# Attention on one core: which of two queues copies which keys and queries

## The chip, the cores and the metric

The kernel runs on one core of a Trainium2 chip. The metric is the device time of one execution in microseconds (us). Five engines run their own instruction streams and meet at semaphores: TensorE (PE, its weight loads shown as PEld), VectorE (DVE), ScalarE (ACT), GpSimd (POOL) and SyncE (SP). Transfers are issued by SyncE and by GpSimd, each on a queue of its own, and are carried out by 16 DMA engines that the queues share.

## The reference

Eight batches of 1024 rows with 256 features pass through a graph layer and an attention layer; each is added to its input and normalized.

```python
x = _layernorm(x + (adj @ x) @ weight + bias)            # first layer
q, k, v = (x @ W + b for W, b in (q, k, v))               # 8 heads of 32 features
scores = q @ k.T / sqrt(32) + (1 - adj) * -1e9
out = softmax(scores) @ v @ Wo + bo
x = _layernorm(x + out)
```

## The kernel before, in words

The first layer takes all eight batches one after the other; its code is not touched. The second layer, `layer_norm_2`, goes through the batches again. A batch has a front and then its attention.

The front turns the batch's rows, projects queries and keys in eight units (two groups of four heads, two halves of the columns, queries and keys; `project_qk`, line 1000) and projects the values (line 1009). Every product is computed in a split form, with a high and a low part of each operand. ScalarE writes the high part of a projected unit (`qk_high`, line 748), VectorE the low part (`qk_low`, line 840). VectorE counts the finished units in the semaphore `qk_lo_ready`. The results lie in a staging tile, for the first group in the second half of `probsT`: 32 partitions for each of four heads.

The attention has 64 steps, one for each head and each tile of 128 queries. A score (line 1040) is one product over 96 partitions: the queries stand there as high, low, high and the keys as high, high, low, so the three terms of the split product are summed by one matmul. That layout is made by copies from the staging tile into `q_parts` and `k_parts`. `place_head` issues three of them for one head's queries or keys, each 32 partitions by 4 KB, 128 KB in all. So the first group needs 24 copies, and the first four steps of a batch need one head each: step i waits for all six copies of head i (`wait_placed`). Step i also waits for the exponentials of step i - 2 (line 796), which follow the masking of the scores on VectorE (line 874). After the first two scores of a batch TensorE projects the last two units of queries and keys; from the third step on it turns the probabilities back (line 1065).

Two engines issue the copies. `pool_copies` lists those of the first group that are GpSimd's: the keys of heads 1, 2 and 3. SyncE issues the rest in the order queries 0, keys 0, queries 1, queries 2, queries 3. It waits for the third finished unit before the queries of head 0 and for the fourth before the keys of head 0; GpSimd waits for the fourth unit. The second group's copies are all SyncE's, head by head.

Behind the copies, GpSimd normalizes the batch before (line 728), and SyncE waits for that, stores its result (line 660), issues the second group and loads what the next batch needs (lines 656 and 653).

Batches 0 to 6 run in a hardware loop on TensorE, ScalarE and VectorE: the body is the attention of one batch followed by the front of the next. So the front of batch 0 stands ahead of the loop, the jump back to the body's start falls between the front and the attention of batches 1 to 6, and batch 7's attention stands behind the loop.

Of the kernel before, what the change touches and what calls it, by code (L numbers as in the profile page):

```python
# [39 lines left out]
def build(nc, x, adj, weights, biases, out):  # L40
# [11 lines left out]
    with ExitStack() as whole:  # L52
# [3 lines left out]
        def sem(ctx, name):  # L56
# [24 lines left out]
        layer_norm_1(nc, sb, sem, x, adj, weights, biases, x1_dram, shared,  # L81
                     (B, N, D, NT, DC, HALVES, TPH, GROUPS, SCALE))
        layer_norm_2(nc, sb, sem, x1_dram, out, shared, (B, N, D, NT, DC, HALVES, TPH, HD, HG, GROUPS))


# [373 lines left out]
def layer_norm_2(nc, sb, sem, x1_dram, out, shared, sizes):  # L459
    B, N, D, NT, DC, HALVES, TPH, HD, HG, GROUPS = sizes  # L460
# [20 lines left out]
    with ExitStack() as ctx:  # L481
# [63 lines left out]
        def rows(dram, b):  # L545
            return dram[b].rearrange("(t p) d -> p t d", p=P)

        def staged(g, which):

            if g == 0:  # L550
                return probsT[:, 1, 2 * which * N:2 * (which + 1) * N].rearrange("p (w n) -> p w n", w=2)
            return x1[:].rearrange("p (w t) d -> p w (t d)", w=2) if which else q1_staged[:]
# [54 lines left out]
        late_low = {0: (QF - 3,), 1: (QF - 2, QF - 1)}  # L607


        pool_copies = [(1, 1), (2, 1), (3, 1)]  # L610

        def wait_placed(engine, head, batches):

            by_pool = sum(PARTS for hd, which in pool_copies if hd == head)
            for semaphore, copies in ((parts_placed[head], 2 * PARTS - by_pool), (placed_by_pool[head], by_pool)):
                if copies:
                    engine.wait_ge(semaphore, 16 * copies * batches)

        def place_head(queue, g, hh, which):

            parts, order = ((q_parts, (0, 1, 0)), (k_parts, (0, 0, 1)))[which]
            for r, part in enumerate(order):
                queue.dma_start(parts[r * HD:(r + 1) * HD, HG * g + hh, :].bitcast(F32),  # L623
                                staged(g, which)[hh * HD:(hh + 1) * HD, part, :]) \
                     .then_inc((placed_by_pool if g == 0 and (hh, which) in pool_copies else parts_placed)
                               [HG * g + hh], 16)
# [3 lines left out]
        def at(b, per, n):  # L630

            assert n > 0
            return b * per + n
# [3 lines left out]
        @block.sync  # L637
        def _(sp):
            def place(b, g):

                for hh in range(HG):
                    for which in range(2):
                        if hh == 0:

                            sp.wait_ge(qk_lo_ready, at(b, QF, 4 * g + 3 + which))
                        if g or (hh, which) not in pool_copies:
                            place_head(sp, g, hh, which)

            def load_x1(b):

                for head in range(HG, HEADS):
                    wait_placed(sp, head, b)
                sp.dma_start(x1[:], rows(x1_dram, b)).then_inc(x1_loaded, 16)

            def residual(b):
                sp.dma_start(h[:], rows(x1_dram, b)).then_inc(res_loaded, 16)

            def result(b):
                sp.wait_ge(normed, b + 1)
                sp.dma_start(rows(out, b), h[:]).then_inc(stored, 16)  # L660

            def batch(b, last):

                place(b + 1, 0)
                result(b)
                place(b + 1, 1)
                sp.wait_ge(stored, 16 * b + 16)
                residual(b + 1)
                if not last:
                    load_x1(b + 2)  # L670

            sp.wait_ge(x1_stored, 16 * B)
            residual(0)
            place(0, 0)
            place(0, 1)
            load_x1(1)
            with sp.Fori(0, B - 2) as b:
                batch(b, False)
            batch(B - 2, True)
            sp.wait_ge(normed, B)  # L680
            sp.dma_start(rows(out, B - 1)[:, 0:POOL_SHARE], h[:, 0:POOL_SHARE]).then_inc(stored, 16)
            sp.wait_ge(normed_by_dve, 1)
            sp.dma_start(rows(out, B - 1)[:, POOL_SHARE:NT], h[:, POOL_SHARE:NT]).then_inc(stored, 16)
            sp.wait_ge(stored, 16 * (B + 1))
# [477 lines left out]
```

## Time and profile before

| | |
|---|---|
| median of three runs | 1539.06 us (1538.66 to 1542.21) |
| profiled execution | 1539.64 us, its span 1537.5 us |
| TensorE busy | 1465.2 us (95%) |
| VectorE busy | 1160.6 us (75%) |
| ScalarE busy | 1096.5 us (71%) |
| GpSimd busy | 295.9 us (19%) |
| mean granted TensorE clock | 0.989 of full speed |

The span runs from the first to the last instruction of the profiled execution; its own time is 2.1 us longer. Busy shares are of the span. In the rows below, L623 is line 623 of the kernel, "SPq" an instruction that SyncE's queue issues, and a bracket at the end of a row gives the idle time of the engine before it and what ended it ("issue" means nothing that the profile shows).

### The profile page before, as it was taken

To read this page: it belongs to the slowest core of one execution; us is meant where nothing else is said; L and a number is where in the kernel's file an instruction comes from. 1 tells how busy PE (TensorE), PEld (TensorE's weight loads), DVE (VectorE), ACT (ScalarE), POOL (GpSimd) and SP (SyncE) were. 2 spreads that over 40 slices of the span, in tenths; PEclk is the share of its full clock that TensorE was granted. 3 is DMA by queue.
4 is the path that set the end of the run, shared out by engine and by line. 5 is a ranking of instruction groups with operands and counts; after the bars stand their busy time and mean duration, and the time that the engine had idled before them with its cause. 6 is when DMAs were issued, how large, how long until landed. Compare 5 with 4: busy or idle time off the path is not lost.

```text
span 1537.5 us, 43307 instructions
## 1 busy us (share of the span) xinstructions
PE 1465.2 (95%) x15936; PEld 1227.1 (80%) x15936; DVE 1160.6 (75%) x2420; ACT 1096.5 (71%) x2008; POOL 295.9 (19%) x429
## 2 busy tenths in 40 slices
PE   7999997999989999999899989999999999999996
PEld 6888886788878887888788868887788778887885
DVE  5544345788778887888688868886888688878886
ACT  4221211798779876998599859985998599868985
POOL 5232430121122112211220122102211211022111
PEclk9999999999999999999999999999999999999998
DMA  6112223700081007200630054004500360026000
GB/s 209 56 55 75 89 82 94 180 2 3 2 206 44 2 2 180 71 2 3 161 90 2 2 136 114 2 3 113 137 2 2 77 173 2 3 50 172 2 2 29
DMA packets 64710, 101.08 MB, mean 66 GB/s; under 512 B 7536, under 2 KB 50160, under 8 KB 64496
## 3 DMA queue, kind: packets, MB, share of 16 engines
q1 hardware_dynamic: 61040, 88.76, 21.4%
q0 software_dynamic: 3456, 9.44, 2.6%
q8 instruction: 137, 2.24, 0.6%
q14 instruction: 77, 0.63, 0.1%
HBM read 31.07 MB, written 16.78 MB: 31 GB/s over the span
## 4 chain that ended last, share of the span: by engine, by line
PE 72%; issue 5%; DVE 2%; ACT 2%; SPq 1%; DMA 1%; DVEq 0%; ACTq 0%; POOL 0%
PE psum L1065 26%; PE psum L1040 18%; PE psum L1086 17%; PE psum L1009 4%; PE psum L1000 4%; SPq L623 1%; PE psum L977 1%; DVE psum L874 1%; PE psum L1072 1%; DMA q_parts<-probsT 1%; DVE probsT L887 1%; ACT probs L796 1%; DMA k_parts<-probsT 0%; ACT probsT L789 0%; DVE far L874 0%
## 5 line engine op out<-in xcount | busy, mean ns | idle before, releaser
L874 DVE CUSTOM_DVE_ANT_0 psum<-psum,mask 128x1024 f32<-128x1024 f32 x512 | 628.6, 1228 | 153.6 <-PE psum L1040 103.7
L796 ACT ACTIVATE probs<-psum,far 128x1024 f32<-128x1024 f32 x512 | 573.1, 1119 | 74.2 <-DVE far L874 64.7
L1065 PE MATMUL psum<-ident,probs 128*128 128x128 f32 x4096 | 535.4, 273 | 0.5
L1065 PEld LDWEIGHTS psum<-ident,probs 128*128 128x128 f32 x4096 | 474.1, 141 | 70.4 <-ACT probsT L782 11.6
L1040 PE MATMUL psum<-k_parts,q_parts 96*128 96x512 f32 x1024 | 369.2, 442 | 35.4 <-issue 16.3
L782 ACT ACTIVATE probsT<-psum 128x512 f32<-128x512 f32 x512 | 304.4, 595 | 24.7 <-PE psum L1065 22.9
L1086 PE MATMUL psum<-probsT,v 128*32 128x128 f32 x8192 | 276.7, 276 | 2.4 <-ACT probsT L789 2.4
L887 DVE COPY probsT<-psum 128x512 f32<-128x512 f32 x384 | 260.2, 678 | 0.0
L1086 PEld LDWEIGHTS psum<-probsT,v 128*32 128x32 f32 x8192 | 208.0, 109 | 45.4 <-issue 39.8
L1040 PEld LDWEIGHTS psum<-k_parts,q_parts 96*128 96x128 f32 x1024 | 155.4, 191 | 100.3 <-issue 72.0
L703 POOL TENSOR_TENSOR recip_wide<-recip,ones 128x128 f32<-128x128 f32 x128 | 51.1, 399 | 693.0 <-DVE recip L892 693.0
L410 PE MATMUL psum<-adjT_hi,x_hi 128*128 128x512 f32 x256 | 101.2, 395 | 4.8 <-POOL x_lo L206 4.8
L297 DVE TENSOR_TENSOR fT_lo<-psum,fT_hi 128x512 fp32r<-128x512 f32 x32 | 22.1, 690 | 108.7 <-ACT fT_hi L244 108.7
L244 ACT ACTIVATE fT_hi<-psum 128x512 fp32r<-128x512 f32 x32 | 19.1, 598 | 118.2 <-PE psum L410 118.2
L796 ACT ACTIVATION_READ_ACCUMULATOR probs<-psum,far 128x1 f32 x512 | 103.0, 201 | 0.0
L410 PE MATMUL psum<-adjT_hi,x_lo 128*128 128x512 f32 x256 | 100.4, 392 | 0.0
L410 PE MATMUL psum<-adjT_lo,x_hi 128*128 128x512 f32 x256 | 99.9, 390 | 0.0
L711 POOL TENSOR_TENSOR fT_lo<-o_full,fT_hi 128x128 fp32r<-128x128 f32 x112 | 51.2, 457 | 241.1 <-DVE fT_hi L901 241.1
L789 ACT ACTIVATE probsT<-psum 128x512 f32<-128x512 f32 x128 | 76.2, 595 | 0.0
L874 DVE DVE_READ_ACCUMULATOR2_ANT far<- 128x1 f32 x512 | 72.6, 142 | 0.0
L1009 PE MATMUL psum<-w_hi,fT_hi 128*128 128x256 f32 x240 | 71.9, 300 | 0.0
L1009 PE MATMUL psum<-w_hi,fT_lo 128*128 128x256 f32 x240 | 66.8, 278 | 0.0
(90 smaller groups left out, 1607.8 us busy)
## 6 DMA issues: line engine op xcount, KB each, us to landing
q_parts<-probsT SPq DMA_DIRECT2D x96, 128.0 KB, 3.1
q_parts<-q_staged SPq DMA_DIRECT2D x96, 128.0 KB, 2.8
k_parts<-x SPq DMA_DIRECT2D x96, 128.0 KB, 2.6
k_parts<-probsT POOLq DMA_DIRECT2D x72, 128.0 KB, 5.1
xin<-in_x SPq DMA_DIRECT2D x8, 1024.0 KB, 6.6
x_rows<-h SPq DMA_DIRECT2D x8, 1024.0 KB, 8.7
x<-x_rows SPq DMA_DIRECT2D x8, 1024.0 KB, 8.1
h<-x_rows SPq DMA_DIRECT2D x8, 1024.0 KB, 5.7
```

What stands on the lines that cost most here:

```text
L410: ins = pe.matmul(psum[:, c, :], lhsT, rhs, start=(mt == 0 and n == 0), stop=(mt == NT - 1 and n == 2))
L711: pool.tensor_tensor(low, o_full[:], high.bitcast(F32), ALU.subtract) \
L782: act.activation(probsT_of(s)[:, hh, 0:TPH, :].rearrange("p k q -> p (k q)"), psum[:, ring_bank("even", i), :], ACT.Copy).then_inc(act_tak ...
L789: act.activation(probsT_of(s)[:, hh, TPH:NT, :].rearrange("p k q -> p (k q)"), psum[:, ring_bank("odd", i), :], ACT.Copy).then_inc(act_tak ...
L796: act.activation(probs[:, i % 2], slot(i), ACT.Exp, bias=far[:, i:i + 1], scale=-1.0, accum_out=sums[:, i // HG, i % HG:i % HG + 1]).then_ ...
L874: dve.tensor_tensor_reduce(slot(i), slot(i), mask[:, i // HG % NT, :], 1.0, FAR, ALU.add, ALU.min, far[:, i:i + 1]).then_inc(masked, 1)
L887: dve.tensor_copy(probsT_of(s)[:, hh, TPH:NT, :].rearrange("p k q -> p (k q)"), psum[:, ring_bank("odd", i), :]).then_inc(dve_taken, 1)
L1000: ins = pe.matmul(psum[:, qk_banks[f], :], lhsT, rhs, start=(dc == 0 and n == 0), stop=(dc == DC - 1 and n == 2))
L1009: ins = pe.matmul(psum[:, bank, slot_cols], lhsT, rhs, start=(dc == 0 and n == 0), stop=(dc == DC - 1 and n == 2))
L1040: ins = pe.matmul(psum[:, 2 * (i % 2) + half, :], q_parts[0:PARTS * HD, head, qt * P:(qt + 1) * P], k_parts[0:PARTS * HD, head, half * BAN ...
L1065: ins = pe.transpose(psum[:, ring_bank(kind, i), t * P:(t + 1) * P], probs[:, i % 2, kt * P:(kt + 1) * P], ident[:])
L1086: ins = pe.matmul(psum[hh * HD:(hh + 1) * HD, O_BANK, 0:P], v[:, kt, head * HD:(head + 1) * HD], probsT_of(s)[:, hh, kt, :], start=(kt == ...
```

## The change

The list of GpSimd's copies becomes the keys of all four heads of the first group. SyncE leaves out what is on that list, and with the keys of head 0 it leaves out the wait for the fourth unit that stood in front of them. Its order for the first group is then queries 0, 1, 2, 3, behind one wait for the third unit. GpSimd's order is keys 0, 1, 2, 3, behind its wait for the fourth unit. The number of copies, their sizes and the semaphores that the readers wait for stay as they are, except that three copies of head 0 are counted in `placed_by_pool` and no longer in `parts_placed`. The second group is not changed.

```diff
-        pool_copies = [(1, 1), (2, 1), (3, 1)]
+        pool_copies = [(hh, 1) for hh in range(HG)]
...
                 for hh in range(HG):
                     for which in range(2):
+                        if g == 0 and (hh, which) in pool_copies:
+                            continue
                         if hh == 0:
-
                             sp.wait_ge(qk_lo_ready, at(b, QF, 4 * g + 3 + which))
-                        if g or (hh, which) not in pool_copies:
-                            place_head(sp, g, hh, which)
+                        place_head(sp, g, hh, which)
```

## Rows read from the trace of the kernel before

**Rows 1.** The page: its first line.
```profile
span 1537.5 us, 43307 instructions
```

**Rows 2.** The page: the chain that ended last, by line.
```profile
PE psum L1065 26%; PE psum L1040 18%; PE psum L1086 17%; PE psum L1009 4%; PE psum L1000 4%; SPq L623 1%; PE psum L977 1%; DVE psum L874 1%; PE psum L1072 1%; DMA q_parts<-probsT 1%; DVE probsT L887 1%; ACT probs L796 1%; DMA k_parts<-probsT 0%; ACT probsT L789 0%; DVE far L874 0%
```

**Rows 3.** Timeline of SyncE, last batch: start, length (us), instruction, count.
```profile
1374.29 1.78 SPq L623 DMA_DIRECT2D q_parts<-probsT  x3
1376.12 2.01 SPq L623 DMA_DIRECT2D k_parts<-probsT  x3
1378.17 9.84 SPq L623 DMA_DIRECT2D q_parts<-probsT  x9
1388.05 0.58 SPq L660 DMA_DIRECT2D out<-h  x1
```

**Rows 4.** Timeline of GpSimd, last batch.
```profile
1376.32 4.42 POOL L623 DMA_DIRECT2D k_parts<-probsT  x9 [8.26 <-DVE probsT L840]
1380.78 4.31 POOL L728 TENSOR_SCALAR h<-h,rstd,shift 128x256 f32<-128x256 f32 x8
```

**Rows 5.** Key copies, last batch, by threes: issue ns, first and last issue; landing.
```profile
L623 SPq DMA_DIRECT2D k_parts<-probsT x3: 592/597/733, 1376.1 to 1377.4; - x3
...
DMA to landing us min/median/max: 2.4/4.2/5.1
...
L623 POOL DMA_DIRECT2D k_parts<-probsT x3: 489/489/561, 1376.3 to 1377.4; - x3
...
DMA to landing us min/median/max: 2.9/3.9/4.9
...
L623 POOL DMA_DIRECT2D k_parts<-probsT x3: 489/489/492, 1377.8 to 1378.8; - x3
...
DMA to landing us min/median/max: 4.9/5.4/6.2
...
L623 POOL DMA_DIRECT2D k_parts<-probsT x3: 489/492/492, 1379.3 to 1380.3; - x3
...
DMA to landing us min/median/max: 5.8/5.9/6.3
```

**Rows 6.** The chain that ended last, last batch: start, length, what.
```profile
1381.14 6.79 DMA q_parts<-probsT
```

**Rows 7.** Timeline of TensorE, last batch: scores of heads 0 to 3.
```profile
1382.53 0.72 PE L1040 MATMUL psum<-k_parts,q_parts 96*128 96x512 f32 x2
...
1387.97 0.73 PE L1040 MATMUL psum<-k_parts,q_parts 96*128 96x512 f32 x2 [3.33 <-DMA q_parts<-probsT]
...
1390.25 1.05 PE L1040 MATMUL psum<-k_parts,q_parts 96*128 96x512 f32 x2
...
1392.66 0.86 PE L1040 MATMUL psum<-k_parts,q_parts 96*128 96x512 f32 x2
```

**Rows 8.** Windows, last batch: busy per engine, then clock, DMA share, GB/s.
```profile
1374.29:1390.10 15.81, 12.36 (x76) 10.47 (x75) 8.08 (x22) 6.88 (x10) 8.73 (x17) 0.98 0.91 213
```

**Rows 9.** Timeline, first batch: first copies; scores of heads 0, 1 and 3.
```profile
265.33 1.89 SPq L623 DMA_DIRECT2D q_parts<-probsT  x3
...
275.25 0.73 PE L1040 MATMUL psum<-k_parts,q_parts 96*128 96x512 f32 x2 [1.87 <-DMA k_parts<-probsT]
...
278.35 1.21 PE L1040 MATMUL psum<-k_parts,q_parts 96*128 96x512 f32 x2 [0.64 <-DMA q_parts<-probsT]
...
284.00 0.73 PE L1040 MATMUL psum<-k_parts,q_parts 96*128 96x512 f32 x2
```

**Rows 10.** Timeline of batch 1, behind the loop's jump; batches 2 to 6 alike.
```profile
435.26 0.73 PE L1040 MATMUL psum<-k_parts,q_parts 96*128 96x512 f32 x2 [3.23 <-issue]
...
437.07 1.28 ACT L748 ACT_TABLE_LOAD   x1 [4.32 <-issue]
...
437.67 1.23 DVE L874 CUSTOM_DVE_ANT_0 psum<-psum,mask 128x1024 f32<-128x1024 f32 x1 [5.50 <-issue]
```

**Rows 11.** The chain that ended last, batch 3, behind keys 0 landing.
```profile
749.25 1.96 issue
```

## The prediction

> **What bounds the kernel now.** I read the page first. Its chain ends over a span of 1537.5 us [rows 1], and the matmul lines carry almost all of it: the transposes of line 1065, the scores of line 1040 and the products of line 1086 [rows 2]. Only two entries of that chain can be touched here, the issues of line 623 on SyncE's queue (1%, some 15 us over all batches) and the landing of query copies (1%). So I looked next at where a batch's first scores begin, eight times in the run, and which wait ends last there.
>
> In what follows t is the time since SyncE issued the first query copy of that batch: 1374.29 in the last batch [rows 3], 265.33 in the first [rows 9]. A head is one part of 128 KB copies: three for its queries, three for its keys; a score needs all six of its own head. I number the copies of each queue by slots of three. SyncE's queue holds now q0, k0, q1, q2, q3; GpSimd's holds k1, k2, k3. SyncE starts k0 at t 1.83 (1376.12) [rows 3], GpSimd starts k1 at t 2.03 (1376.32) [rows 4]: the two queues set out side by side.
>
> The landings are found by adding the issue time of a slot's last copy and its time to landing [rows 5]. SyncE's second slot (k0): 1377.4 + 5.1, t 8.2. GpSimd's first slot (k1): 1377.4 + 4.9, t 8.0; its second (k2): 1378.8 + 6.2, t 10.7; its third (k3): 1380.3 + 6.3 at most, t 12.3. SyncE's third slot (q1) lands at 1381.14 + 6.79, t 13.64 [rows 6]. SyncE's fourth and fifth (q2, q3) fill the time to about t 15.8; over the stretch to there the DMA engines are busy to 0.91 [rows 8], so the copies are near the rate at which these transfers go, and what an order can change is who waits.
>
> Now the scores of the last batch [rows 7]: score 0 at t 8.24, right behind k0; score 1 at t 13.68, after 3.33 us in which TensorE stood still for q1; score 2 at t 15.96; score 3 at t 18.37. The reader is to see that k1 lay ready some 5 us before q1: the queries of head 1 stand behind k0 on SyncE's queue while GpSimd runs ahead with keys that nobody can use yet. In the first batch it is the same with another 1.87 us: TensorE waits for k0 until t 9.92 and for q1 until t 13.02, and score 3 is at t 18.67 [rows 9].
>
> The six batches between are different. There the loop body ends between the front and the first scores. TensorE is back after 3.23 us of "issue", ScalarE after 4.32, VectorE after 5.50, waiting for nothing that the profile names [rows 10]; the first and the last batch, which are entered without that jump, show no such rows. In batch 3 the chain has k0 landing at 749.25 and then 1.96 us of "issue" before the score [rows 11]. ScalarE comes back last in effect: behind 437.07 stand a table load of 1.28 us, a high part and then the first exponential, which score 2 waits for [rows 10].
>
> **The change part by part.** Nothing is removed: 24 copies of 128 KB go as before. SyncE's queue becomes q0, q1, q2, q3 (12 issues, was 15), GpSimd's k0, k1, k2, k3 (12, was 9). By slots, the two queues look as they did up to GpSimd's ninth copy; only the names on the slots differ, and a last slot moves from SyncE to GpSimd. So I price each head by the slot that it now has.
>
> Last batch. Head 0: k0 takes GpSimd's first slot, t 8.0 in place of 8.2; score 0 stays at 8.24, gain nothing. Head 1: q1 takes SyncE's second slot, t 8.2, k1 GpSimd's second, t 10.7; score 1 goes from 13.68 to 10.75, 2.9 us earlier. Head 2: q2 takes SyncE's third slot, 13.64, k2 GpSimd's third, 12.3; score 2 from 15.96 to 13.7, 2.3 earlier. Head 3 has slots that no row shows. Earliest: GpSimd's slots follow each other by 2.7 and 1.6 us, so t 13.9 to 15.0; TensorE is free at about 15.2, as an estimate: score 2 from 13.7, its 0.73 us, and about as much for the eight transposes behind it [rows 7]. Latest: the bytes are the same, so all should be in by about 15.8, and 0.7 more if the store below cuts in, 16.5. Score 3 then stands at 15.2 to 16.5 in place of 18.37, a gain of 1.9 to 3.2; I take 15.9, a gain of 2.5. After score 3 the pipeline is as before, so the gain of this step is what the batch keeps.
>
> First batch. k0 in GpSimd's first slot is there at about t 8.0; TensorE was ready at 275.25 - 1.87, t 8.05. So score 0 goes from 9.92 to 8.1, score 1 from 13.02 to about 10.7, score 3 from 18.67 to 15.2 to 16.5: a gain of 2.2 to 3.5, I take 2.8.
>
> Six looped batches: nothing. Their cover is the return from the jump: score 1 will be issued earlier, and then score 2 waits for the same exponential. Were that cover gone, each would behave like the last batch and gain about 2.5. The slots of both queues are unchanged until t 12.3, so I see no reason for the return itself to move.
>
> GpSimd's three extra issues: 0.49 us each [rows 5], 1.5 us. Behind them on GpSimd stand the eight normalizations of the previous batch, 4.31 us from 1380.78 [rows 4], and behind those the store of SyncE. They end at t 12.3 rather than 10.8. SyncE has three issues fewer and reaches its wait for them earlier, so the store of 1024 KB moves from 1388.05, t 13.8 [rows 3], to about 12.3. No one waits for it before the next residual; what it can hurt is the last keys, counted above. SyncE loses its wait between q0 and k0, which cost no more than 0.05 us here.
>
> The software queue itself: the first key copy took 2.9 us to land from GpSimd and 2.4 from SyncE, the third 4.9 against 5.1 [rows 5]. The first pair favours SyncE by 0.5 and the third, which decides, GpSimd by 0.2; I take no difference. The Trainium skill, "DMA: Bandwidth & Descriptors", section "Specifications", speaks against the change: it gives the GpSimd path about 1 us to the first byte and SyncE's 0.6. By that, as an estimate, k3 would come 0.4 later in both batches and the gain would be 4.5; the trace agrees for the first copy of a slot and not for the last.
>
> Sum: 2.5 + 2.8 + 6 x 0 = 5.3 us, between 4.1 and 6.7. The profiled execution lasted 1539.64, 0.6 above the median of 1539.06 and within the three runs shown; from the median, 1533.8. Measurements of this kernel tell about 0.3%, 4.6 us, from no change, so the forecast lies close to that edge: 1534.4.
>
> **Rivals.**
> Looped batches gain too. For it: in them too TensorE waits for copies now and then, and a lighter start on SyncE's side might bring the jumping engines back sooner. Against: rows 10 name no copy. At 0.5 to 1 us for each of six, 3 to 6 us more: 1528 to 1531.
>
> The gain is half given back. The store now enters while k3 and q3 are in flight; at 213 GB/s [rows 8] three copies take 1.8 us, and if it takes half of the engines from them k3 comes up to 2 us later, so that the last batch keeps 0.5 and only the first, which has no store, keeps 2.8: 1535.8; with the first batch's score 3 late as well, up to 1539. For it: k3 now stands last on one queue. Against: q3 stands ahead of the store on SyncE's queue.
>
> Slower: k3 as GpSimd's fourth slot comes after its deadline in every batch. The point is t 18.4, where score 3 stands now; each us beyond costs 8 in all, and the 5.3 are gone, so 1 us late is 1547. For it: four slots on one queue, and GpSimd issues by software. Against: from 12.3 to 18.4 are 6.1 us, more than twice the widest step between slots. The Trainium skill, "SBUF — State Buffer", section "SBUF: two separate sides", has a mechanism for it: VectorE in certain copy modes locks GpSimd out of the port through which it writes descriptors. The issues here last 489 to 561 ns beside a working VectorE [rows 5], so this trace shows no such lock.
>
> **How the numbers follow.** The forecast 0.60, its own range 1532.4 to 1535.0, two thirds of it beyond the edge of 0.3%; looped batches gain 0.10; half given back 0.20; slower 0.10, a little of it within 0.3%. Faster: 0.40 + 0.10 = 0.50; same: 0.20 + 0.20 + 0.01 = 0.41; slower 0.09. The range 1530 to 1539 takes in the forecast, nearly all of the second rival and the nearer part of the first, and leaves out the slower one.
>
> **What would show it.** In the last batch score 1 near t 10.8 with no long idle before it, score 3 near 16; in the first, score 0 near t 8.1. In the looped batches TensorE, ScalarE and VectorE still end their idle on "issue", at times within some tenths of now. GpSimd's twelve issues last 0.49 us each. The prediction is wrong if k0 lands later than t 8.5, if head 3's last copy lands later than t 16.5, or if the returns from the jump move.

## The result, and the profile after

The changed kernel takes 1557.05 us, median of four runs (1552.36 to 1559.70), against 1538.86 (1537.71 to 1542.21) before, also of four: ratio 1.0115, 95% interval 1.010 to 1.0131. It is 18 us slower; the forecast was 5 us faster. The execution profiled here lasted 1558.49 us. Three lines of its page, the last two with the median time from issue to landing (3.1 and 5.1 us before):

```profile
span 1556.6 us, 43308 instructions
...
q_parts<-probsT SPq DMA_DIRECT2D x96, 128.0 KB, 4.5
k_parts<-probsT POOLq DMA_DIRECT2D x96, 128.0 KB, 6.1
```

Both queues' copies take longer, SyncE's too, though it has three fewer.

**Where the 19.1 us of span went.** From SyncE's first query copy in one batch to that in the next, the batches lasted 158.57 us (the first), 950.4 (the six looped ones together) and 163.25 (the last, to the end of the span) before, and 157.97, 967.6 and 165.59 after. The first batch gained 0.6, the six looped batches lost 17.2, about 2.9 each. Of the last batch's 2.3 nothing belongs to the kernel's work: its last score starts only 0.1 us later after the batch's beginning than before. The 2.3 come after the last store's issue; in the timelines of SyncE, before and then after, that is at

```profile
1531.82 0.49 SPq L683 DMA_DIRECT2D out<-h  x1
```
```profile
1548.59 0.49 SPq L683 DMA_DIRECT2D out<-h  x1
```

and the span goes on for 5.7 us behind it in the one and 8.0 in the other, though this store lands 4.1 us after its issue in both. So the loop is the case. TensorE's waits over the whole run say how, first before, then after (total us, times, longest):

```profile
PE psum L1040 <- issue: 16.3, 6, 3.2
PE psum L1040 <- ACT probs L796: 8.6, 16, 1.0
```
```profile
PE psum L1040 <- issue: 20.3, 7, 3.9
PE psum L1040 <- ACT probs L796: 15.9, 13, 2.8
```

Scores wait 7.3 us more for ScalarE's exponentials and 4.0 more for "issue". Besides, TensorE is busy for 1472.8 us with the same instructions, 7.6 more, at a mean granted clock of 0.978 instead of 0.989.

**A looped batch.** The timeline of batch 1, which answers to [rows 10] (SyncE, TensorE, ScalarE, VectorE):

```profile
423.41 14.88 SPq L623 DMA_DIRECT2D q_parts<-probsT  x12
438.47 0.44 SPq L660 DMA_DIRECT2D out<-h  x1
...
434.64 0.97 PE L1040 MATMUL psum<-k_parts,q_parts 96*128 96x512 f32 x2 [3.09 <-issue]
...
439.87 1.28 ACT L748 ACT_TABLE_LOAD   x1 [7.60 <-issue]
...
439.87 1.23 DVE L874 CUSTOM_DVE_ANT_0 psum<-psum,mask 128x1024 f32<-128x1024 f32 x1 [8.18 <-issue]
```

With t as in the prediction (here from 423.41), ScalarE is back at t 16.46, where it was at 13.17, after 7.60 us of issue instead of 4.32; VectorE at 16.46 instead of 13.77. TensorE, at 11.23, is no later than the 11.36 of before in this batch. The chain of waits shows what the 16.46 decides (start, length, what):

```profile
431.70 8.09 issue
439.79 0.06 ACTq L821
...
441.17 0.07 ACT q_staged L748
...
441.75 1.21 ACT probs L796 x2
...
443.00 0.75 PE psum L1040 x2
```

Eight microseconds of issue on ScalarE, then table load, high part, the exponential of step 0, and score 2 at t 19.59, where it stood at 16.35 before.

What was different just before? The DMA traffic from t 10 to 13 of batch 1, before, with each queue's share of the 16 engines' time; q1 is SyncE's queue, q0 GpSimd's, and q14, "instruction", carries a few packets at each jump (as does q8, of the same kind, which comes up again at run 16):

```profile
q1 hardware_dynamic: 193, 0.55, 67.5%
q0 software_dynamic: 64, 0.15, 22.0%
...
q14 instruction: 2, 0.02, 1.6%
```

The same stretch after, and then t 13 to 16:

```profile
q0 software_dynamic: 200, 0.54, 83.6%
q1 hardware_dynamic: 39, 0.11, 18.2%
...
q1 hardware_dynamic: 171, 0.48, 71.3%
q0 software_dynamic: 48, 0.10, 17.0%
...
q14 instruction: 2, 0.02, 1.5%
```

While GpSimd's queue holds copies, it has most of the engines; SyncE's share and the two instruction packets come when it is nearly drained. In before that is at t 10 to 12, in after, with three more copies, 2.5 us later. ScalarE and VectorE start about 2 us behind the q14 packets in both; that these packets are their instructions is inferred from that order.

**The last batch.** Timelines of SyncE and GpSimd (answering to [rows 3, 4]), and of TensorE's scores 0 to 3 [rows 7]:

```profile
1391.02 14.92 SPq L623 DMA_DIRECT2D q_parts<-probsT  x12
1405.98 0.58 SPq L660 DMA_DIRECT2D out<-h  x1
...
1393.05 5.86 POOL L623 DMA_DIRECT2D k_parts<-probsT  x12 [8.26 <-DVE probsT L840]
...
1399.17 0.70 PE L1040 MATMUL psum<-k_parts,q_parts 96*128 96x512 f32 x2
...
1401.88 0.70 PE L1040 MATMUL psum<-k_parts,q_parts 96*128 96x512 f32 x2 [0.63 <-issue]
...
1407.02 0.73 PE L1040 MATMUL psum<-k_parts,q_parts 96*128 96x512 f32 x2 [3.05 <-DMA q_parts<-probsT]
...
1409.01 1.20 PE L1040 MATMUL psum<-k_parts,q_parts 96*128 96x512 f32 x2
```

Score 1 stands at t 10.86, 2.8 us earlier than before; but TensorE then waits for queries 2, score 2 is at 16.00 as before, and score 3 at 17.99 instead of 18.37. The landing that ends the wait, in the chain (compare [rows 6]), and GpSimd's twelve copies, issue and time to landing (compare [rows 5]):

```profile
1398.40 8.57 DMA q_parts<-probsT
```
```profile
L623 POOL DMA_DIRECT2D k_parts<-probsT x12: 489/490/558, 1393.0 to 1398.4; - x12
...
DMA to landing us min/median/max: 2.9/6.1/7.6
```

The copy in SyncE's third slot lands at 1406.97, t 15.95, 8.57 us after its issue. In the first batch it is the same: score 0 at t 8.02, score 1 at 10.34, then

```profile
281.11 1.04 PE L1040 MATMUL psum<-k_parts,q_parts 96*128 96x512 f32 x2 [3.20 <-DMA q_parts<-probsT]
```

and score 3 at 18.07 instead of 18.67 [rows 9].

### The profile page after: what moved, and what is told of

Its sections match the earlier page's. It is cut to its first block, busy times and chain, and to the rows that moved or that the text cites. A ratio compares the mean times of both kernels' runs of the same rounds, so it can differ in the third digit from the quotient of the medians.

```text
span 1556.6 us, 43308 instructions
## 1 busy us (share of the span) xinstructions
PE 1472.8 (95%) x15936; PEld 1235.4 (79%) x15936; DVE 1162.0 (75%) x2420; ACT 1096.9 (70%) x2008; POOL 307.4 (20%) x453
## 3 DMA queue, kind: packets, MB, share of 16 engines
q1 hardware_dynamic: 59888, 85.61, 20.5%
## 4 chain that ended last, share of the span: by engine, by line
PE 72%; issue 6%; DVE 2%; ACT 2%; DMA 1%; SPq 1%; ACTq 0%; POOL 0%; DVEq 0%; POOLq 0%
PE psum L1065 27%; PE psum L1040 18%; PE psum L1086 17%; PE psum L1009 4%; PE psum L1000 4%; SPq L623 1%; PE psum L977 1%; DMA q_parts<-probsT 1%; PE psum L1072 1%; DVE psum L874 1%; ACT probs L796 1%; DVE probsT L887 0%; DMA k_parts<-probsT 0%; ACT probsT L789 0%; ACT probsT L782 0%
## 5 line engine op out<-in xcount | busy, mean ns | idle before, releaser
L1065 PEld LDWEIGHTS psum<-ident,probs 128*128 128x128 f32 x4096 | 476.7, 141 | 71.3 <-ACT probsT L782 11.7
L1040 PE MATMUL psum<-k_parts,q_parts 96*128 96x512 f32 x1024 | 372.9, 446 | 44.2 <-issue 20.3
L244 ACT ACTIVATE fT_hi<-psum 128x512 fp32r<-128x512 f32 x32 | 19.1, 598 | 117.1 <-PE psum L410 117.1
```

Of the source, the lines that this page charges most:

```text
L1040: ins = pe.matmul(psum[:, 2 * (i % 2) + half, :], q_parts[0:PARTS * HD, head, qt * P:(qt + 1) * P], k_parts[0:PARTS * HD, head, half * BAN ...
L1065: ins = pe.transpose(psum[:, ring_bank(kind, i), t * P:(t + 1) * P], probs[:, i % 2, kt * P:(kt + 1) * P], ident[:])
```

## The experiments

The theory: the depth of GpSimd's queue is the cause; as long as its copies last, the instruction packets behind the loop's jump and SyncE's query copies have to wait. The rivals: more bytes in flight, whoever issues them; the store, which comes at another time; and the new pairing of keys and queries itself. All kernels and what they gave, each ratio against runs of before on the same chip; on the right means over the six looped batches of the profiled execution, in t (score 3 to the batch's end takes some 140 us, so the last column follows score 3). They come from one execution each, which lasted up to 5.6 us more (run 1) or 5.2 less (run 9) than its kernel's median, so a few tenths in them decide nothing:

| kernel | GpSimd's copies | median us | ratio (95%) | TensorE back | ScalarE back | score 2 | score 3 | batch |
|---|---|---|---|---|---|---|---|---|
| before | k1 k2 k3 | 1538.86 | 1 | 10.9 | 13.5 | 16.6 | 18.4 | 158.4 |
| after | k0 k1 k2 k3 | 1557.05 | 1.0115 (1.010–1.0131) | 11.4 | 16.2 | 19.4 | 21.3 | 161.3 |
| 1 | k0 k1 k2 | 1544.75 | 1.0033 (1.002–1.0045) | 11.8 | 14.3 | 18.4 | 20.4 | 160.3 |
| 2 | as after, store held | 1554.99 | 1.0108 (1.0088–1.0127) | 11.6 | 15.4 | 18.8 | 20.5 | 160.7 |
| 3 | k1 k2 k3 + 3 | 1556.19 | 1.0119 (1.0088–1.0149) | 11.3 | 15.3 | 18.7 | 20.7 | 160.6 |
| 4 | k1 k2 k3 (SyncE + 3) | 1571.94 | 1.0214 (1.0196–1.0231) | 11.0 | 13.3 | 20.7 | 22.9 | 162.6 |
| 5 | k1 k2 k3 + 3 | 1557.69 | 1.0116 (1.0092–1.014) | 10.9 | 15.2 | 18.8 | 20.9 | 160.7 |
| 6 | k1 k2 k3 (SyncE + 3) | 1540.93 | 1.0014 (1.0004–1.0023) | 11.0 | 13.4 | 17.0 | 19.0 | 158.8 |
| 7 | k1 k2 | 1530.93 | 0.9947 (0.993–0.9963) | 11.1 | 11.7 | 16.6 | 18.7 | 158.3 |
| 8 | none | 1550.67 | 1.0071 (1.0052–1.009) | 8.9 | 11.5 | 15.9 | 19.9 | 160.7 |
| 9 | k0 k1, later k2 k3 | 1550.38 | 1.0083 (1.0056–1.011) | 11.2 | 11.7 | 16.5 | 18.3 | 159.2 |
| 10 | k1, later k3 | 1531.55 | 0.9944 (0.9925–0.9963) | 10.0 | 11.3 | 16.3 | 18.5 | 158.5 |
| 11 | k1 k2, later k3 | 1540.50 | 1.0013 (1.000–1.0026) | 10.7 | 11.5 | 15.6 | 17.8 | 158.0 |
| 12 | k0 k2 k3 | 1541.42 | 1.0011 (0.9999–1.0022) | 11.4 | 13.5 | 17.4 | 19.3 | 159.3 |
| 13 | as 9, store first | 1561.22 | 1.0134 (1.0114–1.0154) | 11.3 | 12.0 | 19.2 | 21.1 | 161.2 |
| 14 | as 11, store first | 1540.57 | 1.0007 (0.999–1.0024) | 11.3 | 12.0 | 16.3 | 18.8 | 158.4 |
| 15 | k1, later k2 k3, store first | 1543.15 | 1.0031 (1.0018–1.0043) | 10.2 | 11.0 | 15.8 | 18.9 | 158.4 |
| 16 | k0 k1 | 1545.14 | 1.0025 (1.001–1.0039) | 12.0 | 12.2 | 18.4 | 20.4 | 160.3 |
| 17 | k1 k0 | 1545.72 | 1.0039 (1.0023–1.0055) | 11.6 | 11.9 | 17.8 | 19.8 | 159.7 |
| 18 | k0 k2 | 1536.81 | 0.9972 (0.996–0.9984) | 11.3 | 11.9 | 16.5 | 18.6 | 158.4 |

ScalarE came back within 0.7 us of what the depth of the queue had let expect in every run. The times did not follow as well: in runs 1, 4, 8, 9, 11, 13, 15 and 16 they missed what was expected, in run 12 narrowly.

**Runs 1 and 2: the fourth slot, and the store.** Run 1 gives keys 3 back to SyncE, as its last copies:

```diff
-        pool_copies = [(hh, 1) for hh in range(HG)]
+        pool_copies = [(hh, 1) for hh in range(HG - 1)]
...
+                        if g == 0 and which == 1:
+                            sp.wait_ge(qk_lo_ready, at(b, QF, 4))
```

> The changed kernel with GpSimd's list cut to the keys of heads 0, 1 and 2 (nine copies, as before the change); SyncE copies queries 0 to 3 and then keys 3, behind a wait for the fourth unit. Theory A (the depth of GpSimd's queue): GpSimd's copies take most of the DMA engines while they last and hold back the instruction refill of ScalarE and VectorE behind the loop's jump; with nine copies the first instruction of ScalarE behind the jump is back at t 13 to 14.1 (t from the first query copy) instead of 16.4, and the time is 1532 to 1541. Theory B (the order: queries ahead, or a store that starts earlier because SyncE ends sooner): the return stays at t 16 and the time above 1550.

Two thirds of the loss go: 12 us of 18. ScalarE is back at t 14.3 instead of 16.2. About 6 us over before remain with nine copies on either side, so something in the change's order has a price of its own (runs 12 and 16 to 18).

Run 2 is the changed kernel with SyncE's store held until every copy of the first group has landed, at t 17.5 to 19:

```diff
+                for head in range(HG):
+                    wait_placed(sp, head, b + 2)
...
```

> The changed kernel with SyncE's store of the batch before held until all copies of the first group have landed. Theory A: nothing comes back, the return stays at t 16 and the time at 1550 to 1560. Theory B in the form of the earlier store: the return goes back to t 13.5 and the time to 1545 or less.

The loss stays, within the intervals of both. The store isn't the cause.

**Runs 3 to 6: the queue or the bytes.** Before's order, with three more copies of 128 KB from the staging tile into partitions 96 to 127 of `k_parts`, which nothing reads: in run 3 at the end of GpSimd's list, in run 4 at the end of SyncE's, counted with heads 1, 2 and 3. Run 3's:

```diff
+                for hh, which in pool_copies:
+                    pool.dma_start(k_parts[PARTS * HD:P, hh, :].bitcast(F32),
+                                   staged(0, 1)[hh * HD:(hh + 1) * HD, 0, :]).then_inc(placed_by_pool[hh], 16)
```

> The kernel before with three more copies of 128 KB at the end of GpSimd's list, from the staged keys to partitions 96 to 127 of the keys' tile, which nothing reads. Order and SyncE's queue are those of before. Theory A: the return of ScalarE and VectorE moves from t 13.5 to about 16, and the time is 1552 to 1562. Theory B: the return stays at t 13.5 and the time within 1538 to 1543.

> The kernel before with the same three more copies at the end of SyncE's list for the first group. Theory A: the return stays at t 13 to 14.1 and the time is 1537 to 1543. Theory C (the bytes in flight, whatever the queue): the return and the time move as with three more on GpSimd, 1550 or more.

The times of these two don't decide, since head 1 had to wait for an extra copy that stood last on its queue; in run 4 that moved score 1 to t 17.4 by itself. The returns do: ScalarE back at t 15.3 with the extra copies on GpSimd, 13.3, as before, with them on SyncE. Runs 5 and 6 count all three with head 3 alone:

```diff
-            for semaphore, copies in ((parts_placed[head], 2 * PARTS - by_pool), (placed_by_pool[head], by_pool)):
+            more = 3 if head == HG - 1 else 0
+            for semaphore, copies in ((parts_placed[head], 2 * PARTS - by_pool), (placed_by_pool[head], by_pool + more)):
```

> The kernel before with the three more copies at the end of GpSimd's list, now counted for head 3 alone, so that no earlier score waits for them. Theory A (depth of GpSimd's queue): ScalarE returns behind the loop's jump at t 15 to 16.5 (13.2 to 14.1 before) and the time is 1550 to 1558. Theory B (order or store of the change): return at t 13.5, 1537 to 1543.

> The kernel before with the three more copies at the end of SyncE's list, counted for head 3 alone. Theory A: the return stays at t 13 to 14; the time rises only by what head 3 is late: its last copy lands near t 18.3, where score 3 stands, 1538 to 1546. Theory C (the bytes in flight on any queue): return at t 15 to 16.5 and 1550 or more.

Batch 2 (t from 584.53) of run 5, TensorE's score 1 and ScalarE's first instruction behind the jump, and ScalarE's in batch 2 (t from 581.58) of run 6:

```profile
600.02 1.22 PE L1044 MATMUL psum<-k_parts,q_parts 96*128 96x512 f32 x2 [2.21 <-DMA q_parts<-probsT]
...
599.54 1.28 ACT L752 ACT_TABLE_LOAD   x1 [6.16 <-issue]
```
```profile
594.96 1.28 ACT L753 ACT_TABLE_LOAD   x1 [4.53 <-issue]
```

The same 384 KB cost 19 us on GpSimd's queue and 2.4 on SyncE's. With them on GpSimd, ScalarE is back at t 15.01 rather than 13.38, and SyncE's queries 1, whose place on their own queue didn't change, land at 15.4, so that score 1 waits until 15.49. Both effects of the change appear, without its order. That speaks for the queue and against the bytes. But the two runs differ in more than the queue, since SyncE's extra copies go out last, in batch 2 of run 6 at

```profile
595.75 1.89 SPq L651 DMA_DIRECT2D k_parts<-probsT  x3
```

t 14.17, behind ScalarE's return, while GpSimd's are all issued by t 7.9. In before GpSimd has up to eight copies under way at once, in after and run 5 ten; SyncE never has more than seven of the first group's in any run. Busy engines alone do not hold the q14 packets back: in the last batch of run 8 SyncE's copies alone keep the engines busy to 0.92 (from 1392 to 1403), and the packets come at t 9.9, against 11.4 in the last batch of before and 13.4 in that of after. So the copies that GpSimd has under way at the jump set ScalarE's return; whether as many on SyncE's queue would do the same, no run shows.

**Runs 7 and 8: a shallower queue.** Before with six copies on GpSimd (run 7), and with none, an empty list (run 8); SyncE issues the others in their places.

```diff
-        pool_copies = [(1, 1), (2, 1), (3, 1)]
+        pool_copies = [(1, 1), (2, 1)]
```

> The kernel before with the keys of head 3 moved to SyncE (its last six copies are queries 3 and keys 3), so GpSimd copies the keys of heads 1 and 2 alone: six copies. Theory A: the return of ScalarE and VectorE comes 1.5 to 2.5 us earlier than before, t 11 to 12, and with it the looped batches by 1 to 2 us each: 1526 to 1533. Theory B or C: the return stays at t 13.5, the time within 1536 to 1543.

> The kernel before with all 24 copies of the first group on SyncE, head by head. Theory A: the return is as early as it gets, t 11 to 12 for ScalarE and VectorE, and what sets the scores is SyncE's own pace: head 1 at t 10 to 11, head 2 at 13 to 14, head 3 at 16 to 17: 1522 to 1535. Theory C: return at t 13.5 as before, since the bytes are the same.

ScalarE in batch 2 of run 7 (t from 581.12), and TensorE's scores 1 and 3 in batch 2 of run 8 (t from 584.73):

```profile
592.43 1.28 ACT L748 ACT_TABLE_LOAD   x1 [2.44 <-issue]
```
```profile
597.45 0.72 PE L1040 MATMUL psum<-k_parts,q_parts 96*128 96x512 f32 x2 [1.69 <-DMA k_parts<-probsT]
...
605.01 1.22 PE L1040 MATMUL psum<-k_parts,q_parts 96*128 96x512 f32 x2 [2.56 <-DMA k_parts<-probsT]
```

With six copies ScalarE is back at t 11.31, and the kernel is faster than both, by 7.6 us against before. Its looped batches don't show that gain: in the profiled execution they last 158.3 us, 158.4 in before. Of the 4.7 us by which its span is shorter, 1.0 lie in the first batch and 3.3 in the last, where queries 1 land at t 11.5 instead of 13.6. With none ScalarE is back no sooner (11.5 in the mean), TensorE at 8.9; but keys 1 are waited for until t 12.7 and keys 3 until 20.3. SyncE alone issues one copy in about 0.64 us, and in the last batch, at that pace, keys 1 land at t 9.4. In each looped batch two of its issues last 1.3 to 2.2 us instead, each beside a packet of 16 KB on q8 (begun at t 5.6 to 5.9 and 9.1 to 9.8), and keys 1 land at 10.8 to 12.7; the copies seem to lose time to the instruction packets as well. The depth that pays is in between. For 0, 6, 9 and 12 copies the q14 packets of the looped batches begin near t 9.1, 9.5, 11.2 and 13.7.

**Runs 9 to 11 and 13 to 15: the depth cut in time.** Run 9 is the changed kernel, but GpSimd issues keys 2 and 3 only when keys 1 have landed:

```diff
+                    if hh == 2:
+                        pool.wait_ge(placed_by_pool[1], 16 * PARTS * (b + 1))
+                        pool.sem_inc(passed, 1)
```

> The changed kernel, all 24 copies on the same queues in the same order, but GpSimd issues the keys of heads 2 and 3 only when those of head 1 have landed, so that six of its copies at most are under way. Theory A (depth): the refill of ScalarE and VectorE goes through in the gap, ScalarE returns at t 11 to 13 (16.4 in the changed kernel), and 12 to 25 us of the 18 come back: 1532 to 1545. Theory D (it is enough that GpSimd copies twelve, or that the queries go first): the return stays past t 15, 1550 or more.

The return follows the depth, 11.7 instead of 16.2, and score 3 is where it was before the change. But GpSimd's normalization and the store behind it now wait too, and the next residual comes late to GpSimd, which its waits show, and TensorE in turn waits for GpSimd (total, times, longest; no such rows before):

```profile
POOL h L724 <- DMA h<-x_rows: 16.1, 7, 2.9
...
PE psum L1075 <- POOL recip_wide L706: 6.5, 5, 1.5
```

Some 0.8 us of each looped batch is lost further on. Runs 10 and 11 do the same to before, with keys 3 held until queries 1 have landed; run 10 also gives keys 2 to SyncE:

```diff
+                    if hh == 3:
+                        pool.wait_ge(parts_placed[1], 16 * PARTS * (b + 1))
+                        pool.sem_inc(passed, 1)
```

> The kernel before with GpSimd's list cut to the keys of heads 1 and 3, those of head 3 only when the queries of head 1 have landed; SyncE copies queries 0, keys 0, queries 1, queries 2, keys 2, queries 3. Three copies of GpSimd are under way at the jump. Theory A: TensorE returns at t 9 to 10, ScalarE and VectorE at 11 to 12, head 3 is complete by t 16, and the time falls below that with six copies on GpSimd: 1515 to 1529. Against it: no better than six, 1529 to 1535, if the copies and not the return bind by now.

> The kernel before with one wait more: GpSimd issues the keys of head 3 only when the queries of head 1 have landed. Queues, orders and copies are those of before. Theory A: six copies of GpSimd are under way at the jump, ScalarE and VectorE return at t 11 to 12.5 as in the run with six, and the time is 1524 to 1533. Theory C or D: no return moves, 1537 to 1542.

Run 10, three copies at first, ties with run 7. Run 11 has the earliest score 3 of all (17.8) and gains nothing that can be told: the same residual wait is there (13.7 us in all), and its last batch loses some 3.6 us in the stretch of steps 16 to 20, in which TensorE waits 1.9 us for GpSimd and the granted clock is then 0.50 for 3.4 us. In runs 13 (after), 14 and 15 (before) the held copies stand behind the normalization, so that the store isn't held up:

```diff
+            def place_rest(b):
+                pool.wait_ge(placed_by_pool[1], 16 * PARTS * (b + 1))
+                pool.sem_inc(passed, 1)
+                for hh, which in pool_copies:
+                    if hh >= 2:
+                        place_head(pool, 0, hh, which)
```

This is run 13's; runs 14 and 15 wait for `parts_placed[1]`, and run 14 holds head 3 alone.

> The changed kernel in two halves again, but the keys of heads 2 and 3 are issued behind the normalization of the batch before, so that the store and the load of the residual come as early as in the changed kernel. Theory A with the residual as the second wait: ScalarE returns at t 11 to 13 and GpSimd no longer waits for the residual; the time is 1533 to 1542. If the rest of the loss of the first version in halves was something else (the late keys themselves, the clock), 1545 to 1555.

> The kernel before; the keys of head 3 are issued behind the normalization and behind the landing of the queries of head 1. Theory A with the residual as the second wait: six copies at the jump, return at t 11 to 12.5, no wait for the residual: 1525 to 1533. Otherwise 1537 to 1542, as with the late keys and the late store.

> The kernel before; GpSimd issues the keys of head 1 alone at first, and those of heads 2 and 3 behind the normalization and behind the landing of the queries of head 1. Three copies at the jump. Theory A: TensorE back at t 9.5 to 10.5, ScalarE at 11 to 11.5, and 1520 to 1530 if head 2 is complete by t 15; 1530 to 1537 if its keys are late.

The residual wait of run 9 is gone in run 13, and it is slower still. Its batch 2 (t from 583.54): the store's issue in the timeline, and the group of the six held copies:

```profile
594.88 0.43 SPq L660 DMA_DIRECT2D out<-h  x1
```
```profile
L623 POOL DMA_DIRECT2D k_parts<-probsT x6: 489/492/536, 595.4 to 597.9; - x6
...
DMA to landing us min/median/max: 4.9/5.5/6.2
```

The store of 1024 KB goes out at t 11.3, 0.5 us ahead of the held keys; these land at 16.8 to 20.2, and score 2 is at 19.2 in the mean. So in runs 9 and 11 what the held copies gain at the jump is lost to the residual, and in run 13, as far as the order of events tells, to the store; runs 14 and 15 end level with before or just behind it. Only run 10, where SyncE takes the copies that GpSimd gives up, gains.

**Runs 12 and 16 to 18: the order's own price.** Run 12 has nine copies again, keys 0, 2 and 3; SyncE copies queries 0, queries 1, keys 1, queries 2, queries 3. Run 16 is run 1 with `range(2)`: the change's order with six copies. Run 17 turns these two round (keys 1, then keys 0); run 18 has keys 0 and 2, and SyncE queries 0, keys 1, queries 1 and so on.

> GpSimd copies nine, the keys of heads 0, 2 and 3; SyncE queries 0, queries 1, keys 1, queries 2, queries 3. Asks for the 6 us by which nine copies with the keys of heads 0, 1 and 2 were slower than before. If it is that the keys of head 1 (partitions 32 to 63, the same half as 0 to 31) pass on GpSimd's queue while it is fullest, ScalarE returns at t 13 to 14 here and the time is 1535 to 1541; if it is that the keys of head 0 are on GpSimd at all, the return is at t 14.3 and the time 1542 to 1548.

> The changed kernel with the keys of heads 0 and 1 alone on GpSimd, six copies; SyncE copies queries 0, queries 1, queries 2, keys 2, queries 3, keys 3. If the depth of GpSimd's queue decides, ScalarE comes back from the jump at t 11.3 to 12.2, as with the other six-copy kernel, the query copies of head 1 are in by t 9 or so, and the time is 1529 to 1534, whichever heads the six copies belong to. If keys 1 in GpSimd's second slot is what costs (the nine-copy kernel with keys 0, 1, 2 was 6 us slower than before, the one with keys 0, 2, 3 was not), ScalarE comes back at t 12.5 or later and the time is 1536 to 1542.

> Six copies on GpSimd, keys 1 and then keys 0; SyncE copies queries 0, 1, 2, keys 2, queries 3, keys 3. In the kernel with the change's order and six copies ScalarE was back at t 12.0 to 12.6, but TensorE only at 11.6 to 12.7 after 3.5 to 4.3 us of issue, and then its first two scores stood 3.57 us apart. If queries 1 in SyncE's second slot hold up TensorE's return, TensorE is back at 11.6 to 12.7 here too, with 3.57 between the scores. If keys 0 ahead on GpSimd's queue do, TensorE is back at 10.6 to 11.3, as with queries 0, keys 0 on SyncE. Keys 0 land at t 9 to 11.5, which by itself holds no score back beyond 11.5. Time 1540 to 1547 by the first, 1530 to 1537 by the second.

> Six copies on GpSimd, keys 0 and then keys 2; SyncE copies queries 0, keys 1, queries 1, queries 2, queries 3, keys 3. If queries 1 in SyncE's second slot hold up TensorE's return, TensorE is back at t 10.6 to 11.3 here, since keys 1 stand there, with 2 to 3.5 us between the first two scores and a time of 1530 to 1537. If keys 0 ahead on GpSimd's queue do, TensorE is back at 11.6 to 12.7, 3.57 between the scores, 1540 to 1547.

Run 16 fits neither expectation. ScalarE is back at t 12.2, as the depth says, and yet the looped batches are 1.9 us longer than before. Batch 2 (t from 581.95): TensorE's scores 0 and 1, and the window between them (busy of PE, PEld, DVE, ACT, POOL, then the granted clock, DMA share, GB/s); then the window between the same scores in batch 2 of run 7:

```profile
593.86 1.22 PE L1042 MATMUL psum<-k_parts,q_parts 96*128 96x512 f32 x2 [3.56 <-issue]
...
597.43 1.05 PE L1042 MATMUL psum<-k_parts,q_parts 96*128 96x512 f32 x2
```
```profile
593.86:597.43 3.57, 3.57 (x8) 2.80 (x9) 1.90 (x3) 1.28 (x1) 0.00 (x0) 0.50 0.68 154
```
```profile
591.70:593.63 1.93, 1.93 (x8) 1.61 (x9) 0.60 (x1) 1.20 (x1) 0.00 (x0) 1.00 0.94 223
```

In run 16 TensorE stands 3.5 to 4.3 us at the jump in every looped batch, and does the eight matmuls from score 0 to score 1 in 3.57 us at 0.50 of full speed, 1.2 GHz. In this batch of run 7 it had stood 2.44 us and took 1.93 at full speed; in others of run 7 it took up to 3.58, and its looped batches last 156.6 to 159.8 accordingly. So there is a second limit at the jump: TensorE's own return and the clock it returns with. It was hidden in after by ScalarE's, and it is probably what is left in run 1, where the first two scores also stand 3.57 us apart in all six batches.

What TensorE's return hangs on, the packets of q8 show. In all 120 looped batches of the twenty kernels one packet of 16 KB on q8 ends 1.6 to 1.9 us before score 0 starts (1.8 to 2.4 in run 17). It begins in the mean at t 8.0 in before, 8.6 in after, 5.7 in run 8 and 9.2 in run 16. For batch 2 of run 16, t 9 to 10, and of run 9 (t from 583.04), t 8 to 9:

```profile
q8 instruction: 1, 0.02, 5.8%
```
```profile
q8 instruction: 1, 0.02, 5.8%
```

Why it begins later in run 16 is not settled. Run 18 has keys 0 first on GpSimd, as run 16 has, and is faster than before: that alone isn't it. Queries 1 directly behind queries 0 on SyncE aren't enough either: run 9 issues the same copies in the same order as run 16 up to t 8.8, each within 0.3 us of its time there, and its packet begins at t 8.0 to 9.0, in run 16 at 8.8 to 9.7. Run 17 has queries 1 second too; its packet begins at 8.5 in the mean, and its score 0 then waits until t 11.5 for keys 0 themselves. Run 12 lies between.

## Why the prediction was wrong, step by step

**What bounds the first scores** was read rightly: with keys 0 on GpSimd and queries 1 second on SyncE, scores 0 and 1 stood at t 8.02 and 10.34 in the first batch and at 8.15 and 10.86 in the last, against 8.1, 10.7, 8.24 and 10.75 forecast.

**"Six looped batches: nothing … so I see no reason for the return itself to move"**: this step failed, and it is nearly the whole result, 17.2 us. It took equal slots up to t 12.3 for equal traffic. But the return in before hung on the moment at which GpSimd's queue runs dry, and a fourth slot on it moves that moment. [Rows 10] show the return as "issue" and name no copy, so the argument that no copy is in it was read from what a view doesn't name; the traffic by queue would have shown the instruction packets at t 11.2 in before, beside GpSimd's last landings at 12.3. Run 5 shows that three more copies on this queue move the return without the change's order, run 6 that three more at the end of SyncE's list don't, and run 7 that fewer on GpSimd bring it forward.

**"I price each head by the slot that it now has"**: right for GpSimd and wrong for SyncE's third slot, which lands at t 15.95 instead of 13.64. A slot's landing depends on what the other queue still holds. SyncE's copies get their turn as GpSimd's drains, and run 5 moves queries 1 in the same way (to 15.4) with nothing changed on SyncE. So in the last batch head 2 gained nothing (0.9 us in the first), and head 3 gained 0.6 us in the first and 0.4 in the last, where 2.8 and 2.5 had been counted.

**GpSimd's extra issues** cost what was forecast (489 to 558 ns each). **The store** did not come earlier, at t 12.3, but at 15.0, because SyncE needs 14.92 us for its twelve issues, single ones of which last over 2 us while GpSimd's queue drains; run 2 shows that its place costs little. **The sum** gave 1533.8 from the median; the 0.6 us between that and the forecast of 1534.4 have no term.

**The rivals.** "Slower" was given 0.09, and named the wrong mechanism: keys 3 land at t 15.0 at the latest (last issue 1398.4, at most 7.6 us), far ahead of its deadline of 18.4. "Looped batches gain too" had the loop moving, with the wrong sign. Run 7, with a lighter GpSimd queue, comes nearest to it: ScalarE is back 1.7 us sooner in the mean, and yet the looped batches of its profiled execution are no shorter. The Trainium skill's figure for the first byte ("DMA: Bandwidth & Descriptors", section "Specifications"), which spoke against the change, would, as an estimate, have cost 0.8 us in all. The runs show a price more than twenty times that, and not in the first byte: GpSimd's quickest key copy of the last batch lands in 2.9 us as before. The same page of the Trainium skill, section "Queues, rings and completion order", says that each DMA engine takes its queues in turn, packet by packet, and that row 14 of them is the runtime's own, for "refill" among other things. The second agrees with the q14 packets at each jump, of kind "instruction"; the packets of q8 are of that kind too. Equal turns are not what the rows show: 200 packets of GpSimd's to 39 of SyncE's in 3 us, with copies of SyncE's outstanding; whether SyncE's packets stood ready at the engines, no run here shows.

Three things stay open: whether as many copies under way on SyncE's queue would move the return as well; why TensorE's packet begins later in run 16 than in run 9; and where the medians of runs 7 and 10 gain what their profiled executions, each the slowest of its four (1534.80 and 1537.05), don't show, 3.9 us in run 7.

## What to carry to other kernels

Work moved to GpSimd's queue isn't priced by its issues or its bytes: ask what else needs the DMA engines while that queue drains, the other queue's copies and the instructions behind a loop's jump above all. Idle time put down to "issue" behind a jump isn't a constant; set it beside the DMA traffic by queue before calling it independent of the copies. And try depths in between: here six copies on GpSimd (run 7) and three, with three more later (run 10), gave the fastest kernels, 1530.93 and 1531.55 us, while none, nine and twelve were slower. Which copies they are counts as well: with six others runs 16 and 17 took 1545.14 and 1545.72.

## What the runs showed of the hardware

In 3 us in which both queues had copies outstanding, the packets of GpSimd's queue took 83.6% of the DMA engines' time and those of SyncE's 18.2%. SyncE alone issued one 128 KB copy in 0.64 us, some 205 GB/s, with the engines busy to 0.92. Behind every jump TensorE started 1.6 to 2.4 us after one 16 KB packet of the instruction queue q8 had ended. The same eight matmuls took 1.93 us or 3.57 us behind the jump, at a granted clock of 1.00 or 0.50. And from the last store's issue to the end of the span two executions differed by 2.3 us, with the store's own time the same.
